# One of sixteen products of u and B per sequence on GpSimd, from a copy that ScalarE makes, and two scans exchanged

## What was changed

Step 2 of each sequence no longer has its product on VectorE. ScalarE copies the spread u of step 2 from PSUM to a buffer in SBUF, GpSimd multiplies that buffer by B in place, and VectorE scans it from there. VectorE runs step 3 (its product and its scan) ahead of the scan of step 2. Since the copy, not a scan, now empties step 2's pair of banks, the spreads of steps 4 and 5 wait for one scan fewer, and the spread of step 4 waits for the copy too. The spread of step 3 keeps its wait for the scan of step 1, whose pair of banks it shares.

```diff
+APART = 2
...
+            B["apart"] = m1[:].rearrange("p h c -> p (h c)")[:, CONV * 2 * P + 2 * P:CONV * 2 * P + 2 * P + 2 * SEQ]
...
 def burst(n, g, l, p, ahead):                                     # TensorE
                 if n == 0:
                     pe.wait_ge(s["u"], g + 1)
-                pe.wait_ge(s["h"], k + 3)
+                if n == APART + 2:
+                    pe.wait_ge(s["ucopy"], g + 1)
+                pe.wait_ge(s["h"], k + (2 if n in (APART + 2, APART + 3) else 3))
...
 def decay(n, k):                                                  # ScalarE
-                act.wait_ge(s["h"], k + 1)
+                act.wait_ge(s["h"], k + (2 if n == APART + DEEP else 1))
...
 def states(lo, hi, g, l, p, before, after, ahead):                # ScalarE
                 for n in range(lo, hi):
+                    if g is not None and n == APART:
+                        act.wait_ge(s["ufull"], g * STATES + n + 1)
+                        act_copy(B["apart"].rearrange("p (k t) -> p k t", k=2), ps_u_pair(n)).then_inc(s["ucopy"], 1)
                     if g is not None and (n + 1 < STATES or after is not None):
                         decay((n + 1) % STATES, g * STATES + (n + 1))
...
+            def scan(n, g, p):                                    # VectorE
+                k = g * STATES + n
+                dve.wait_ge(s["ufull"], k + 1)
+                nc.vector.tensor_tensor(ps_dbu(n).rearrange("p (k t) -> p k t", k=2), ps_u_pair(n), B["bsb"][:, p, :].unsqueeze(1).to_broadcast([P, 2, SEQ]),
+                                        ALU.mult).then_inc(s["dbu"], 1)
+                dve.wait_ge(s["dbu"], g * (STATES - 1) + n + (0 if n > APART else 1))
+                dve.wait_ge(s["da"], k + 2)
+                dve.wait_ge(s["yfull"], g * 8 + (n // 2 + 1))
+                nc.vector.tensor_tensor_scan(whole(B["h"], n % HDEEP), whole(B["da"], n % DEEP), ps_dbu(n), 0.0, ALU.mult, ALU.add).then_inc(s["h"], 1)
+
+            def scan_apart(g):
+
+                dve.wait_ge(s["apart"], g + 1)
+                dve.wait_ge(s["da"], g * STATES + APART + 2)
+                dve.wait_ge(s["yfull"], g * 8 + (APART // 2 + 1))
+                nc.vector.tensor_tensor_scan(whole(B["h"], APART % HDEEP), whole(B["da"], APART % DEEP), B["apart"], 0.0, ALU.mult, ALU.add).then_inc(s["h"], 1)
...
 def states(lo, hi, g, l, p, before, after, ahead):                # VectorE
-                        dve.wait_ge(s["ufull"], k + 1)
...
+                        if n == APART:
+                            scan(n + 1, g, p)
+                        elif n == APART + 1:
+                            scan_apart(g)
+                        else:
+                            scan(n, g, p)
...
 def states(lo, hi, g, l, p, before, after, ahead):                # GpSimd
+                        if n == APART - 1:
+                            pool.wait_ge(s["ucopy"], g + 1)
+                            pool.wait_ge(s["bev"], g + 1)
+                            apart = B["apart"].rearrange("p (k t) -> p k t", k=2)
+                            nc.gpsimd.tensor_tensor(apart, apart, B["bsb"][:, p, :].unsqueeze(1).to_broadcast([P, 2, SEQ]), ALU.mult).then_inc(s["apart"], 1)
                         if n % 2 == 1:
                             both = B["h"][:, (n - 1) % HDEEP:(n - 1) % HDEEP + 2].rearrange("p s i t -> p (s i) t")
                             pool.wait_ge(s["h"], g * STATES + (n + DEEP + 1))
```

More of the change, by code:

```diff
@@ L149, in program @@
                             "sq xw ms lnv rs hn conv cv xr xe xl xs xi z_full z zr ze zl zg zs xd_full x96 bfull bev cfull cev "
-                            "pick zdt_full abs relu er e w l v q s1 s2 dt u dtfull ufull da dbu h hc yfull yg o_full resid")
+                            "pick zdt_full abs relu er e w l v q s1 s2 dt u dtfull ufull ucopy da dbu apart h hc yfull yg o_full resid")
         fin = phase("fin", "sq ms lnv rs xn")
@@ L1306, in states @@
                     if g is not None:
-                        k = g * STATES + n
                         if n == 0:
                             dve.wait_ge(s["bev"], g + 1)
-                        dve.wait_ge(s["ufull"], k + 1)
[L1311 to L1316, removed]
+                        if n == APART:
[4 more added lines that the diff above has]
+                            scan(n, g, p)
                         if n == 10:
```

## What the kernel has to compute

```python
def mamba_block(x, ...):                # for 4 layers, 8 sequences of 320 tokens each
    ...
    dt = softplus(einsum('bsr,er->bse', dt, dtp_w) + dtp_b)      # 256 channels
    A = -exp(A_log)                                              # 256 channels x 16 states
    dA = exp(dt[..., None] * A)
    dBu = dt[..., None] * Bm[:, :, None, :] * xi[..., None]      # u = dt * xi, then u * B
    def step(h, t):
        da, dbu, c = t
        h = da * h + dbu                                         # the scan over tokens
        return (h, einsum('bes,bs->be', h, c))
    ...
    y = ys + xi * Dp
    y = y * silu(z)
    return einsum('bse,de->bsd', y, op_w)
```

## The kernel as it stood

| what | value |
|---|---|
| time, median of 3 runs | 2372.45 us (2372.07 to 2372.45) |
| the profiled execution's own time | 2374.76 us |
| its span in the trace | 2373.0 us |
| PE busy (matmul) | 2168.3 us, 91% |
| DVE (VectorE) busy | 1942.8 us, 82% |
| POOL (GpSimd) busy | 1434.7 us, 60% |
| ACT (ScalarE) busy | 1354.9 us, 57% |
| products of u and B (line 1311, VectorE) | 512, 415.1 us busy |
| scans (line 1316, VectorE) | 512, 761.3 us busy |
| products of h and C (line 1424, GpSimd) | 256, 757.9 us busy |

### Profiler output for the unedited kernel

The page is one execution under the profiler, slowest core; times in us unless marked ns, Lnnn a source line. Parts: engine busy times, 40 slices in busy tenths (PEclk is TensorE's granted clock), DMA queues, the critical chain, the costliest instruction groups (busy, mean ns, idle before and its releaser), DMA issues.

```text
span 2373.0 us, 36116 instructions
## 1 busy us (share of the span) xinstructions
PE 2168.3 (91%) x13420; PEld 1159.6 (49%) x13420; DVE 1942.8 (82%) x2255; ACT 1354.9 (57%) x2968; POOL 1434.7 (60%) x714
## 2 busy tenths in 40 slices
PE   8999999999988888888888898888887899999999
PEld 5666665575533333333333333333332466666557
DVE  6666657647699999999999999999999666665674
ACT  4555553434566766767677676767665455555333
POOL 3333322213488989989898988989897243334130
PEclk9999999999999999999999999999998899999999
DMA  3000001000200000000000000000000000000000
GB/s 131 1 1 1 1 18 40 1 1 0 93 13 1 1 4 5 14 1 1 3 5 14 1 1 1 7 3 1 1 1 14 1 1 1 1 1 1 0 1 18
DMA packets 9402, 24.17 MB, mean 10 GB/s; under 512 B 1360, under 2 KB 5808, under 8 KB 8208
## 3 DMA queue, kind: packets, MB, share of 16 engines
q1 hardware_dynamic: 9232, 21.87, 2.5%
HBM read 20.82 MB, written 1.05 MB: 9 GB/s over the span
## 4 chain that ended last, share of the span: by engine, by line
PE 49%; DVE 30%; issue 18%; ACT 2%; POOL 1%; DMA 0%; DVEq 0%; POOLq 0%
DVE ps L1311 14%; DVE arena L1316 8%; PE ps L385 6%; PE ps L368 5%; PE ps L396 5%; PE ps L409 5%; PE ps L688 4%; PE ps L1068 3%; PE ps L1000 3%; PE ps L416 2%; PE ps L373 2%; PE ps L663 2%; DVE arena L757 2%; PE ps L650 2%; DVE arena L759 2%
## 5 line engine op out<-in xcount | busy, mean ns | idle before, releaser
L1424 POOL TENSOR_TENSOR arena<-arena 128x1280 f32<-128x1280 f32 x256 | 757.9, 2965 | 119.5 <-DVE arena L1316 119.5
L1316 DVE TENSOR_TENSOR_SCAN arena<-arena,ps 128x640 f32<-128x640 f32 x512 | 761.3, 1487 | 17.7
L1068 PE MATMUL ps<-arena,rep 32*128 32x320 f32 x2048 | 420.1, 486 | 149.6 <-DVE arena L1316 140.1
L1239 ACT ACTIVATE arena<-ps 128x638 f32<-128x638 f32 x512 | 358.5, 700 | 296.7 <-PE ps L1060 283.5
L603 POOL TENSOR_TENSOR arena<-arena 128x1024 f32<-128x1024 f32 x128 | 242.3, 1893 | 413.4 <-DVE arena L522 413.4
L1060 PE MATMUL ps<-arena,rate 32*128 32x320 f32 x2048 | 420.1, 487 | 0.0
L1311 DVE TENSOR_TENSOR ps<-ps,arena 128x640 f32<-128x640 f32 x512 | 415.1, 811 | 3.7 <-PE ps L1068 3.5
L483 ACT ACTIVATE arena<-ps,arena 128x256 f32<-128x256 f32 x512 | 235.5, 473 | 258.3 <-DVE arena L516 258.3
L291 DVE COPY arena<-ps 128x512 f32<-128x512 f32 x436 | 288.4, 684 | 111.7 <-PE ps L409 75.0
L1068 PEld LDWEIGHTS ps<-arena,rep 32*128 32x128 f32 x2048 | 156.3, 185 | 416.6 <-DVE arena L1316 339.4
L288 ACT ACTIVATE arena<-ps 128x512 f32<-128x512 f32 (+2 forms) x380 | 200.6, 530 | 220.5 <-PE ps L668 74.6
(11 more groups left out here) (167 smaller groups left out, 3364.0 us busy)
## 6 DMA issues: line engine op xcount, KB each, us to landing
bq<-in_bq SPq DMA_DIRECT2D x5, 1024.0 KB, 7.3
bo<-in_bo SPq DMA_DIRECT2D x3, 1024.0 KB, 13.6
m<-in_mtaps SPq DMA_DIRECT2D x4, 512.0 KB, 6.4
resid<-in_x SPq DMA_DIRECT2D x4, 256.0 KB, 4.2
wk<-in_wk SPq DMA_DIRECT2D x2, 512.0 KB, 4.3
wv<-in_wv SPq DMA_DIRECT2D x2, 512.0 KB, 7.2
wo<-in_wo SPq DMA_DIRECT2D x2, 512.0 KB, 8.3
wf<-in_wf SPq DMA_DIRECT2D x2, 512.0 KB, 9.2
```

What stands on the lines that cost most here:

```text
L1068: mm = nc.tensor.matmul(ps_u(n, k), rep[rows, q * 8:q * 8 + 8, :].rearrange("p e n -> p (e n)"), B["u"][rows, p, i, :], start=True, stop=True)
L1239: nc.scalar.activation(B["da"][:, n % DEEP, :, 1:SEQ], ps_dt_pair[:, :, 1:SEQ], ACT.Exp).then_inc(s["da"], 1)
L1316: nc.vector.tensor_tensor_scan(whole(B["h"], n % HDEEP), whole(B["da"], n % DEEP), ps_dbu(n), 0.0, ALU.mult, ALU.add).then_inc(s["h"], 1)
L1424: nc.gpsimd.tensor_tensor(both, both, B["csb"][:, p:p + 1, :].to_broadcast([P, 4, SEQ]), ALU.mult).then_inc(s["hc"], 2)
```

## On the chip

Run time went up by 1.3%.

The changed kernel takes 2403.07 us (median of 4 runs, 2400.15 to 2406.04) against 2372.45 us before: 1.0129 times as long, 95% interval 1.0112 to 1.0147. It is slower by 30.6 us, 1.3%; the profiled executions differ by 28.5 us (span 2401.5 against 2373.0 us).

The account below looks back on a forecast made before the run. The prediction took VectorE to bound the Mamba layers: 0.85 us off and about 1.45 us of wait on, net 0.6 us lost per sequence, times 32 about 19 us, giving 2391 us, slower by 0.8%, range 2379 to 2399 us.

Parts of the forecast that it names:

- VectorE sets the pace: Mamba layers: VectorE is busy 295.19 of 300 us, so work removed or a wait added there counts in full.
- The product's 0.85 us: Step 2's product leaves VectorE, from 1325.15 to its scan at 1326.00: 0.85 us off per sequence, 27 us in all.
- Step 3's product can begin about 1.45 us late: VectorE waits about 1.45 us per sequence for step 3's spread, which needs step 1's scan and follows a TensorE convolution.
- The net of 0.6 us per sequence: Wait put on VectorE less product taken off: 0.6 us lost per sequence, times 32 about 19 us.
- GpSimd's load fits beside VectorE's: GpSimd, busy 273.34 of 300 us, stays under VectorE; its new product, estimated 1.45 us, mostly fits idle time, in time.
- The other side: TensorE reaches step 3's spread at scan's end, VectorE waits 0.6 us: 0.25 us won per sequence, 2364 us; faster 0.08.
- Spreads 4 and 5 allowed sooner: TensorE's earlier spreads for steps 4 and 5 gain nothing, since VectorE did not wait; they only avoid a second wait.

## Review

### Why the prediction was right and wrong

The main cause of the 30.6 us is a new wait on VectorE, the engine that sets the pace in the Mamba layers. In every sequence the product of step 3 now waits, 1.36 us in an ordinary one (it starts 1.45 us later than without a wait), for a spread that TensorE cannot begin before the scan of step 1 has emptied the same pair of banks. The product that left VectorE was worth 0.85 us; the scan of step 2, now from SBUF, costs 0.12 us more, and the scan of step 3 starts 0.03 us later behind its product. In sum 0.75 us per sequence (spacing 37.62 to 38.37 us), 24 us over 32. With the spread put where TensorE has time, the kernel still took 2396.2 us; with GpSimd's neighbouring product cut to 8 columns and two convolution taps left out as well, it took 2364.86 us and the spacing was 37.14 us. Of the kernels run, only this one gained by the removed product, and it leaves work out.

- *VectorE sets the pace, and a wait put there counts in full.* Right: the wait is there in every sequence, and nothing downstream hides it.
- *The product's 0.85 us is taken off in full.* Right in size: with the late spread, the neighbouring product of GpSimd and the two taps out of the way, the spacing was 0.48 us under that of before, with 0.28 us of wait left.
- *Step 3's product can begin about 1.45 us late, partly because TensorE is in a convolution.* Right: 2.85 us from scan to product instead of 1.40 us. With those two taps left out the wait was 0.95 us instead of 1.36 us.
- *The net of 0.6 us per sequence, 19 us, up to 2399 us.* This sum is where it failed, by 11 us. The mis-sized term is the scan from SBUF, which I priced like the one from PSUM, without a reason. It takes 1.61 us instead of 1.47 us, because it begins 0.27 us before GpSimd's product with C ends and stands still meanwhile; the next instruction starts 0.12 us later than it did. The scan after the late product also starts 0.03 us later. Together that is 0.15 us per sequence, 5 us over 32. By the steady sequences alone, 24 us, the time would have been about 2396 us, inside the range. What carried it out of the range on top of that is a part that I put at nothing, the start: from the first product to the gate in the second sequence the changed kernel takes 54.87 us where it was 49.76, 5.1 us more, of which two ordinary sequences explain 1.5. From 680 to 690 us its granted clock was 0.69, where the kernel before had 1.00; how much of the other 3.6 us this made stays open. Another 0.75 us was lost ahead of the Mamba layers, where nothing was changed. With the 22.6 us of the other 30 sequences these make the 28.5 us by which the profiled spans differ. It is partly chance that the 30 sequences come to 0.75 us each: in both traces four of them are longer, by 5.8 us in all before and 5.1 us after. The upper bound left no room for terms of this kind.
- *GpSimd's load fits beside VectorE's and its result comes in time.* Right about load and result: the product was done at 1229.12, its scan began at 1231.72. It missed that GpSimd also stops VectorE without any wait in the program. The trace of before already showed this (rows below).
- *The other side: if TensorE reached the spread right at the scan's end, VectorE would wait 0.6 us, and the time would be 2364 us.* Wrong. With the two taps left out and GpSimd's neighbouring product cut, TensorE was free at the scan's end; the wait was 0.95 us, since the spread itself takes 0.82 us, and the kernel took 2383.05 us. With the spread made early the wait was 0.28 us, and the kernel still took 2396.2 us, because the scan of step 2 then began with 1.33 us of GpSimd's product still to run and took 2.68 us. The late spread hid a second limit that was worth the same.
- *Spreads 4 and 5 allowed sooner gain nothing.* The trace agrees: the product of step 4 has no wait. No run changes this alone.

That a scan with two SBUF inputs stands still beside GpSimd is what the rows show. In the changed kernel, in the one with the early spread and in the one without the exchange, 95 scans from SBUF began with 0.26 to 2.84 us of a GpSimd product still to run; each ended 1.34 to 1.36 us after GpSimd did. In the four kernels with GpSimd's neighbouring product cut, all of them found GpSimd idle and took 1.47 us. The Trainium skill, page "SBUF — State Buffer", section "SBUF: two separate sides", says that a VectorE instruction with two SBUF inputs and a GpSimd instruction that reads SBUF exclude each other: whichever starts first has the port pair for the whole instruction, and "the other fully blocks". The traces agree: the scan's time is its own 1.47 us plus what is left of GpSimd's, less 0.12 us, to about 0.01 us in all 95.

The trace of the kernel before already holds this block, at an instruction with two SBUF inputs that the change does not touch. Line 1293 took 3.41 us here and 3.42 us at 1538.41, both times beside a product of GpSimd that had just begun, and 0.80 to 0.83 us in its 29 other executions:

```profile
668.09 2.88 POOL L1424 TENSOR_TENSOR arena<-arena 128x1280 f32<-128x1280 f32 x1
668.24 3.41 DVE L1293 SCALAR_TENSOR_TENSOR arena<-arena 128x640 f32<-128x640 f32 x1 [0.44 <-POOL arena L1394]
```

### What to carry to other kernels

Before moving work off the engine that sets the pace, ask what that work was hiding: here one product covered the spread behind it, and taking it away only moved the wait. Check the second limit as well, because removing the first may give nothing; read where each operand lies, since a VectorE instruction that gets its second input from SBUF instead of PSUM starts to stand still beside GpSimd, and the profile shows that as a longer instruction and not as a wait. When two fixes each show little, try them together and look for the next engine in the queue.

### What the runs showed of the hardware that was not expected

- Each of the 512 scans of the kernel before, with one input in PSUM, took 1.49 us, though GpSimd was busy for 273.34 of 300 us; with both inputs in SBUF the same scan took 1.47 us beside an idle GpSimd and 4.17 us with 2.82 us of GpSimd's product still to run.
- The block goes the other way too: in the kernel before a product of GpSimd that began at 1198.15, 0.08 us after line 1293's instruction on VectorE, took 3.50 us instead of 2.90 us.
- The granted clock shows in the time. Windows of the changed kernel around a sequence with a longer wait (PE, PEld, DVE, ACT and POOL busy, clock, DMA):

```profile
1372.00:1377.00 5.00, 3.51 (x27) 1.62 (x25) 4.93 (x6) 2.25 (x5) 4.86 (x4) 0.87 0.00 0
1377.00:1379.00 2.00, 2.00 (x11) 0.75 (x9) 1.97 (x3) 0.00 (x0) 2.00 (x2) 0.50 0.00 0
```

And the product behind it, in the timeline of the same kernel:

```profile
1384.17 0.83 DVE L1305 TENSOR_TENSOR ps<-ps,arena 128x640 f32<-128x640 f32 x1 [2.36 <-PE ps L1070]
```

In the second window the clock was at 0.50, the lower of its two levels (1.2 GHz); with the 0.87 ahead of it that is some 3.4 us at this level, as an estimate from the windows. TensorE fell behind by about a microsecond, and the wait for step 3's spread was 2.36 us instead of 1.36 us. The three sequences of the changed kernel between 730 and 1840 us that have this wait stand behind the only three slices of 10 us there with a clock below 1.00 (0.83 each, from 1370, 1490 and 1720 us). The kernel before pays as well, though less: with clocks of 0.87 and 0.96 from 1350 to 1370 us and 0.83 from 1390 to 1400 us, two of its sequences took 38.53 and 38.38 us instead of 37.62 us. Executions of the changed kernel lie within 6 us of each other; those of before lay within 0.7, 1.8 and 4.0 us in the three comparisons, so the spread of the times alone does not show that the changed kernel pays more. Why the clock falls, no run here shows.
